# Query and key from dense activations, and a later output projection, in an attention stage with a matrix inverse woven in

## The edit

The two matmuls of query and key stream `qin` as it lies in memory, in place of a view with a stride of eight elements; their results stand in the accumulator in the order (k o). ScalarE's copies out of it read with the stride instead, and write the same tiles as before. The output projection of chunk c-2 moves from just behind the scores to between `newton_t` and `newton_x` of the turn's Newton step; VectorE adds it to x just behind `newton_d`, where it did so just ahead of it. In the last turn, which has no front part, the projection stays where it was.

```diff
@@ -231,9 +231,9 @@
 
             return v_dram[par].rearrange("(e k) (o x) -> (k o) e x", e=8, o=CT)
 
-        def by_time(par):
-
-            return qin[:, par, :].rearrange("p (k o) -> p o k", o=CT)
+        def by_time(ap):
+
+            return ap.rearrange("p (k o) -> p o k", o=CT)
 
         block = ctx.enter_context(nc.Block())
         LAST = NCH // 2 - 1
@@ -506,7 +506,7 @@
                 if not (isinstance(c, int) and c == 0):
                     pe.wait_ge(s_qpar, 2 * c)
                 for i in range(2):
-                    pe.matmul(bank[4][:, 128 * i:128 * i + 128], w_qkv[:, i, :], by_time(par), start=True, stop=True)
+                    pe.matmul(bank[4][:, 128 * i:128 * i + 128], w_qkv[:, i, :], qin[:, par, :], start=True, stop=True)
                 pe.matmul(bank[4][:, 256:384], qin[:, par, :], w_qkv[:, 2, :], start=True, stop=True).then_inc(s_qkv, 1)
 
             def ff_logits(t):
@@ -547,7 +547,7 @@
                                                kbd[64 * h:64 * h + 64, par, 2 * g + o, :, :],
                                                start=(o == 0), stop=(o == 1))
                     mm.then_inc(s_sc, 1)
-                if not (isinstance(c, int) and c < 2):
+                if c >= 2 and not front:
                     attn_o(c - 2)
                 newton_x(n - 1)
                 if ahead:
@@ -568,6 +568,8 @@
                     ff_fc(0, 2)
                 if front:
                     newton_t(n)
+                    if c >= 2:
+                        attn_o(c - 2)
                     newton_x(n)
                 if back:
                     pe.wait_ge(s_ptb, 2 * c)
@@ -892,7 +894,7 @@
             def q_parts(c, par):
 
                 for o in range(2):
-                    src = bank[4][:, 0:CH].rearrange("p (g o s) -> p g o s", g=4, o=2)[:, :, o, :]
+                    src = bank[4][:, 0:CH].rearrange("p (s g o) -> p g o s", g=4, o=2)[:, :, o, :]
                     dst = q_par[:, par, o, :].rearrange("p (g o s) -> p g o s", g=4, o=2)[:, :, o, :]
                     act.activation(dst, src, ACT.Copy).then_inc(s_qpar, 1)
 
@@ -905,7 +907,8 @@
                     else:
                         act.wait_ge(s_vd, 16 * (c - 2))
                 act.wait_ge(s_qkv, c + 1)
-                act.activation(kv[:, par, 0, :], bank[4][:, 128:256], ACT.Copy).then_inc(s_kv, 1)
+                act.activation(kv[:, par, 0, :].rearrange("p (o k) -> p o k", o=CT), by_time(bank[4][:, 128:256]),
+                               ACT.Copy).then_inc(s_kv, 1)
                 act.activation(kv[:, par, 1, :].rearrange("p (n h e) -> p h n e", n=8, h=2),
                                bank[4][:, 256:384].rearrange("p (h n e) -> p h n e", h=2, n=8), ACT.Copy).then_inc(s_v, 1)
 
@@ -1205,7 +1208,7 @@
                 if c in (4, 8, 12):
                     dve.wait_ge(c_wts, 2 + c // 4)
                 at = slice(CH * c, CH * c + CH)
-                dve.tensor_tensor(by_time(par), x_all[:, at].rearrange("p (o k) -> p o k", o=CT),
+                dve.tensor_tensor(by_time(qin[:, par, :]), x_all[:, at].rearrange("p (o k) -> p o k", o=CT),
                                   wts[:, at].rearrange("p (o k) -> p o k", o=CT), ALU.mult).then_inc(s_qin, 1)
 
             def attn_out(b):
@@ -1247,10 +1250,10 @@
                     dve.tensor_tensor(pshift[:, :, :].rearrange("p (k h) t -> p k h t", k=2), sc,
                                       bc(pmax[:, :].rearrange("p (k h) -> p k h", k=2), 3, 16),
                                       ALU.subtract).then_inc(s_psub, 1)
-                if not (isinstance(c, int) and c < 2):
-                    residual(c - 2)
                 if front:
                     newton_d(n)
+                if c >= 2:
+                    residual(c - 2)
                 if c in GROUP_AT:
                     cond_shift(GROUP_AT[c])
                 if c == 0:
```

## The computation

```python
weights = softmax(einsum('bd,bsd->bs', cond, x) / sqrt(D), axis=0)
query = x * weights[..., None]                    # then, for each time s:
qkv = einsum('sbe,fe->sbf', query, in_proj_weight).reshape(S, B, H, 3, hd)
q, k, v = qkv[..., 0, :], qkv[..., 1, :], qkv[..., 2, :]
probs = softmax(einsum('sbhd,tbhd->bhst', q, k) * hd ** -0.5)
attn = einsum('bhst,tbhd->sbhd', probs, v)
x = x + einsum('sbe,fe->sbf', attn, out_weight)
x = x + ffn(logits(x))                            # 128 -> 512 -> 128
# second layer: tanh recurrence, complex scan with inv(V), gated recurrence, FFN
```

## Where the time went without the edit

| | before |
|---|---|
| median time of 3 runs | 459.86 us (457.87 to 460.94) |
| profiled execution: its own time, its span | 456.68 us, 454.9 us |
| PE busy | 388.4 us (85%) |
| DVE busy | 322.3 us (71%) |
| ACT busy | 245.7 us (54%) |
| POOL busy | 195.5 us (43%) |
| granted TensorE clock, mean | 0.67 |
| granted clock from 10 to 70 us; 70 to 80; 100 to 110; 180 to 455 | 1.00; 0.66; 0.70; 0.50 |

### Its profile

One profiled execution on the slowest core, in us unless ns is written; L12 is line 12 of the kernel. 1 busy time (PEld: TensorE's weight loads), 2 busy tenths in 40 slices (PEclk: granted clock), 3 DMA queues, 4 the chain that ended last, 5 costly groups with the idle time before them and its releaser, 6 DMA issues.

```text
span 454.9 us, 13057 instructions
## 1 busy us (share of the span) xinstructions
PE 388.4 (85%) x4294; PEld 302.4 (66%) x4294; DVE 322.3 (71%) x1556; ACT 245.7 (54%) x1209; POOL 195.5 (43%) x498
## 2 busy tenths in 40 slices
PE   4788977879999988899899999999999999897762
PEld 4566665756434557678778778788788788676541
DVE  4787685775315547768878888888888888775684
ACT  2644342332446565546766666667666666553463
POOL 3376854876200552452552542642633633624000
PEclk9999997997989995555555555555555555555555
DMA  7511100111000000000000000000000000000000
GB/s 208 110 19 30 19 19 13 27 20 25 8 0 1 0 3 1 2 2 2 2 1 3 0 3 14 2 3 12 0 0 12 0 0 13 3 2 12 2 12 24
DMA packets 25349, 7.15 MB, mean 16 GB/s; under 512 B 19432, under 2 KB 24624, under 8 KB 25296
## 3 DMA queue, kind: packets, MB, share of 16 engines
q1 hardware_dynamic: 23536, 6.15, 6.0%
q10 hardware_dynamic: 1760, 0.34, 0.4%
HBM read 4.38 MB, written 2.10 MB: 14 GB/s over the span
## 4 chain that ended last, share of the span: by engine, by line
PE 55%; DVE 25%; issue 9%; ACT 7%; POOL 2%; DMA 0%; DVEq 0%; ACTq 0%; POOLq 0%
PE psum L707 9%; PE psum L687 6%; PE psum L678 4%; PE psum L697 4%; PE psum L621 3%; PE psum L610 3%; PE psum L509 3%; DVE rh_hi L1472 3%; PE psum L545 2%; ACT g_r L1009 2%; DVE hg_lo L1522 2%; DVE hg_hi L1518 2%; PE psum L688 2%; DVE rh_lo L1476 2%; POOL kbd L341 2%
## 5 line engine op out<-in xcount | busy, mean ns | idle before, releaser
L401 POOL TENSOR_TENSOR fac_a<-root,inv_a 128x64 f32<-128x64 f32 x16 | 5.1, 319 | 140.4 <-DVE inv_a L1398 140.4
L1009 ACT ACTIVATE g_r<-psum 128x16 f32<-128x16 f32 x128 | 23.5, 184 | 57.0 <-PE psum L688 56.4
L684 PE MATMUL psum<-hg_hi,w_lo 128*128 128x16 f16 x254 | 47.5, 191 | 7.3 <-DVE hg_hi L1518 6.6
L341 POOL TENSOR_TENSOR kbd<-kv,kmask 128x1024 f32<-128x1024 f32 x16 | 32.8, 2050 | 41.6 <-issue 24.4
L1035 ACT ACTIVATE add<-psum 128x16 f32<-128x16 f32 x128 | 23.8, 186 | 42.8 <-PE psum L688 40.1
L684 PEld LDWEIGHTS psum<-hg_hi,w_lo 128*128 128x128 f16 x254 | 32.9, 130 | 20.2 <-DVE hg_hi L1518 18.5
L687 PE MATMUL psum<-hg_lo,w_lo 128*128 128x16 f16 x254 | 38.4, 184 | 7.8 <-DVE hg_lo L1522 2.2
L1472 DVE TENSOR_TENSOR rh_hi<-g_r,hg 128x16 f16<-128x16 f32 x127 | 22.8, 179 | 29.1 <-ACT g_r L1009 26.9
L685 PE MATMUL psum<-hg_hi,w_hi 128*128 128x16 f16 x254 | 43.3, 174 | 0.0
L1018 ACT ACTIVATE h_rnn<-psum,b_rnn 128x16 f32<-128x16 f32 x128 | 35.6, 278 | 11.6 <-PE psum L688 11.3
L1518 DVE TENSOR_TENSOR_SCAN hg_hi<-keep,add 128x32 f16<-128x32 f32 x128 | 28.9, 226 | 15.3 <-ACT add L1035 11.8
(11 more groups left out here) (228 smaller groups left out, 1376.0 us busy)
## 6 DMA issues: line engine op xcount, KB each, us to landing
v_dram<-kv SPq DMA_DIRECT2D x15, 64.0 KB, 2.2
v_c<-v_dram SPq DMA_DIRECT2D x15, 64.0 KB, 1.8
out_t<-x_all SPq DMA_DIRECT2D x7, 128.0 KB, 1.9
x_all<-in_x SPq DMA_DIRECT2D x3, 256.0 KB, 6.1
w_ff<-in_w_ff SPq DMA_DIRECT2D x1, 512.0 KB, 7.5
w_rec<-in_w_rec SPq DMA_DIRECT2D x1, 256.0 KB, 6.1
w_qkv<-in_w_qkv SPq DMA_DIRECT2D x1, 192.0 KB, 2.6
x_all<-in_x SPq DMA_DIRECT2D x1, 192.0 KB, 4.1
```

The costliest lines, as they stand in the source:

```text
L341: pool.tensor_tensor(kbd[:, par, :, :, :], bc(kv[:, par, 0, :].rearrange("p (o s) -> p o s", o=CT), 2, 8), bc(bc(kmask[:, :], 1, CT), 3, 1 ...
L684: pe.matmul(ps, w_lo[:, w, :], hi, start=False, stop=False, skip_group_check=True)
```

## On the chip

Slower: a run takes 1.7% more time than it did.

| | before | after |
|---|---|---|
| median time | 459.86 us | 464.99 us (463.0 to 467.82, 5 runs) |
| profiled execution: time, span | 456.68, 454.9 us | 463.05, 461.2 us |
| PE, DVE busy | 388.4, 322.3 us | 389.9, 329.2 us |
| ACT, POOL busy | 245.7, 195.5 us | 245.0, 194.7 us |
| mean granted clock | 0.670 | 0.654 |

The ratio is 1.017, with a 95% interval of 1.011 to 1.024: slower, where faster was forecast. Differences are therefore given as ratios to the kernel before in the same set of executions, with 95% intervals and over the executions within 1.5% of each kernel's fastest, and single turns are compared in the traces.

A forecast was written before the change was run, and what follows sets the result against it. Each attention turn of about 6 us was taken as bound by a loop through TensorE's products, ScalarE's key copy, GpSimd's key spread and the scores. 0.5 us for each of 14 turns is 7 us: 459.86 less about 7 is 453 us, range 449 to 457.5.

The forecast's parts named there:

- The step that failed: Attention turns: the key's spread starts 0.5 us earlier, so each of 14 turns gains 0.5 us, 7 us in all.
- A second step: Turns bound by VectorE's weight quantization or conditioning softmax: Newton difference 0.9 us sooner, residual waits 0.42 us, about 0.5 us left.
- The strided view: Query and key products in each attention turn: 0.93 us strided, about 0.46 us dense, so 0.47 us go.
- the strided copy on ScalarE: Key's copy out of the accumulator, now read with the stride: costs its 0.28 us as before.
- ScalarE's exponential: Ahead of the key's copy: runs 90.47 to 90.88, so of 0.89 us only 0.5 us arrives.
- The rival in the prediction: Attention turns: denser TensorE gets low clock sooner; five more such turns undo the gain, add 1 us: 461 us; no own chance.

## Review

### Why the prediction was wrong

**The main cause** is the late place of the output projection in turns 12 to 15, by itself and by the longer low clock that went with it. In these turns the Newton iteration has run out, so nothing is left between whose two products the projection could hide. It now stands behind the low-rank products and the logits' product. VectorE adds the projection to x ahead of its weight work and the attention output, and TensorE waits for that output, so these run one behind the other. Turns 12 to 15 took 29.55 us in place of 21.90, which is more than the 6.3 us between the two spans; 6.88 us of it lie in turns 12 and 13, which have the low-rank products. With those four turns alone put back, and the rest of the change kept, the kernel took 456.7 us in place of 465.0 (ratio to before 1.003, 0.997 to 1.008), and they took 20.96 us. With only the low-rank and logits products put behind the projection they took 23.50 us. With nothing but those turns' projection moved in the kernel before, it was slower by 1.0% (0.5 to 1.5%). Part of the chain in turn 12 is a VectorE operation that GpSimd holds up: 2.58 us in place of 1.22, as it now starts while the value's spread runs.

**The low clock is, by an estimate, the larger part of the loss.** At the full level (2.4 GHz) in both places the late order costs 1.6 us (21.00 against 19.42 us, in two kernels with most of VectorE's weight work of turn 11 left out). With the low level (1.2 GHz) for most of turns 12 to 15 in both, it costs 3.6 us (28.94 against 25.34 us, with eight Newton steps left out). By these two prices, and this is the estimate, some 4 to 6 of the 7.65 us come with the low level, which lasted from 94.6 to 118.4 us in place of two stretches of 3.4 us. In the traces the longer stretch goes with the late order: 14 us where only the late projection was moved in the kernel before, and 20 us where the whole move was made and the strided view kept. With the late turns put back, a low stretch that began in turn 11 as well ended at 100 us. The kernel after had a mean clock of 0.643 to 0.654 in its five executions, that with the late turns put back 0.658 to 0.669 in ten. The late order does not always bring it, though: without the weight work of turn 11, and so without TensorE's wait there, the clock stayed full in those turns, in the new order too (one trace).

**The step that failed.** The prediction took 0.5 us as the gain of each of 14 turns, from one turn that has Newton work, and it called only the low clock a danger. The turns differ: from turn 12 on there is no Newton difference to wait for, and other products stand ahead of the projection; there the change cost 7.65 us. That could be read from the program; the gain was not checked in the turns where the Newton steps have run out. A second step failed too: where long VectorE work bounds a turn, about 0.5 us was to be left. It was in turn 8 (8.73 to 8.24 us), but turns 2 and 5 lost 0.5 us each, turn 10 gained 0.1, and turn 11 lost 1.4.

**What held.** The strided view cost what was read from the rows: query and key went from 0.93 to 0.45 us, and the strided copy on ScalarE took 0.26 us, against 0.28 before. The prediction had ScalarE's exponential cap the gain at 0.5 us a turn, and it did: the key's copy began 2.69 us into a turn in place of 3.22. A turn of that kind without long VectorE work went from 6.47 to 5.76 us (turns 4 and 7), 0.2 us more than was counted on.

**What was missed in the early turns.** VectorE's long operations and GpSimd's spreads of key and value hold each other up, and which one goes first was turned round. In turn 11 of the kernel before, the first of two VectorE operations took 0.74 us and the second, held by the key's spread, 2.42 us. In the kernel after, the first took 2.46 us, held by the key's spread, and the second 2.43 us, held by the value's. TensorE waited 3.4 us in place of 1.5, and the turn took 8.43 us in place of 7.07. With the dense query and key alone the same happened in this turn (8.39 us). In turns 2, 5 and 10 of the change a VectorE operation of 0.68 us met the key's spread in the same way and took 2.45 us; turns 2 and 5 each took 6.56 us in place of 6.03. Turns 3 and 6, the ones behind them, held low stretches of 3.4 us that the kernel before has not, and took 7.36 and 8.23 us in place of 6.50 and 8.00. So turns 1 to 10 gave 1.0 us and not 5, and turn 11 took 1.4 us back. The Trainium skill, SBUF — State Buffer, "Who interferes with whom", says that VectorE with two inputs in SBUF and GpSimd take a shared port as a lock, that the one that starts first keeps it for the whole instruction, and that "issue order, not op shape, decides who blocks". The trace agrees in that one of the two is long each time: the spread took 1.93 us beside a held VectorE operation, and 2.47 us where VectorE's first took its 0.74 us. The recorded starts, 0.02 us apart, don't always name the one that goes first: with the dense products alone, a VectorE operation recorded 0.02 us behind the spread took its 0.68 us, and the spread 2.48.

**The rival in the prediction** was a TensorE that is denser and draws the low clock. The low clock came, but density was not seen to bring it. The four falls between 20 and 120 us in the kernel after came within or behind a wait of TensorE for VectorE: of 1.7 us up to 32.3 us, of 1.7 us up to 51.9 us, of 2.8 us up to 74.1 us and of 3.4 us up to 95.6 us. In the kernel before two short stretches began at 100.5 and 107.3 us with no such wait right ahead of them. With the projection moved and the strided view kept, so with nothing denser in TensorE's products, the low level still lasted from 102 to 122 us. A TensorE with less to do, with eight Newton steps left out, got a lower mean clock, 0.645 in place of 0.654. The Trainium skill, TensorE: Matmul & The Clock Gate, "What's actually happening", puts it that the low level is the default and that activity releases it; the falls at waits and the lower mean with less work agree with that, and the two short stretches of the kernel before do not show it.

**What stays open.** The low stretch that begins in turn 11 ends at 100 us in the old order of the late turns and at 118 us in the new one, and the late move alone turned two stretches of 3.4 us of the kernel before into one of 14 us; no run tells the waits inside those turns from their length. Why the part from turn 16 on took 2.0 us less after the change is open too.

### What to carry to other kernels

When an instruction is moved into a gap of a pipelined loop, the gap must be there in every turn: look at the turns where the filler work starts or ends, and at what else is queued there. Sooner is not always shorter: when an operation starts sooner, ask which long operation on another engine it now holds up. And a wait of TensorE can cost more than its length, when the clock falls in it or behind it: look at the granted clock of the turns that follow.

### What was not expected of the hardware

- Two 128x512 VectorE operations took 3.08 us (0.74 and 2.42) when they began 0.06 us ahead of GpSimd's 128x1024 product, and 4.81 us (2.46 and 2.43) when they began 0.02 us behind it and a second GpSimd product followed.
- A matmul's strided operand (a step of eight fp32 elements) costs time at the full clock and little at the low one: two products with two passes each took 0.93 us strided and 0.45 us dense at 1.00, but 0.91 us strided and 0.85 us dense at 0.50. The two rows at 0.50 are from the chains of waits of the kernel before and of the kernel after:

```profile
77.41 0.91 PE psum L509 x4
```

```profile
98.76 0.85 PE psum L509 x4
```

  The Trainium skill, SBUF — State Buffer, "Door 1: The DMA port swizzle", names 16-byte lines that each take a penalty when a pattern steps across them; the trace agrees at the full clock.
- With less work TensorE was granted less: mean clock 0.645 with 18 Newton steps, 0.654 with 26 (0.633 to 0.649 over ten executions, against 0.643 to 0.654 over five).
